# Sparse graph attention: step order of the group loop, masks kept in the adjacency buffers, four buffers, four staged quads

## The diff under test

The mask is written over the first half of the bytes of its own integer buffer, of which there are now four; a transfer may refill a buffer only once that half is packed, and the mask pass no longer waits for packing. A half is packed in the same step in which it is masked, not one half later. The staged quads are four instead of two, and a few small tiles move to make room. In the group loop VectorE begins a step with the searches of the tiles packed in the step before, and score_edges of the next group comes at the end of the step. TensorE sums the group before directly after scores_back, and packs only after max_out; finish comes after select.

```diff
@@ -51,8 +51,9 @@
     XB = 8
     NXB = T // XB
     SETS = [range(0, 8), range(8, 24), range(24, T)]
-    NA = 3
+    NA = 4
     NS = 3
+    NSTAGE = 4
     NBAND = 3
     HALVES = 2 * T
     EARLY = 24
@@ -69,16 +70,8 @@
     def masked_early(j):
         return range(early_halves(j), early_halves(j + 1))
 
-    def packed_early(j):
-        return range(max(0, early_halves(j) - 1), max(0, early_halves(j + 1) - 1))
-
     def masked_in(k):
         return range(halves_before(k), halves_before(k + 1))
-
-    def packed_in(k):
-        def upto_half(n):
-            return HALVES if n == HALVES else n - 1
-        return range(upto_half(halves_before(k)), upto_half(halves_before(k + 1)))
 
     def tiles_of(halves):
         return [h // 2 for h in halves if h % 2 == 1]
@@ -103,7 +96,7 @@
 
         rows = sb("rows", [P, T, D], f32)
         adj_sb = sb("adj_sb", [P, NA, HALF], i32)
-        mask = sb("mask", [P, NA, HALF], bf16)
+        mask = adj_sb[:, :, 0:HALF // 2].bitcast(bf16)
         slots = sb("slots", [P, NS, PG, TW], f32)
         work = sb("work", [P, 3, PG * P], f32)
 
@@ -163,8 +156,8 @@
             taken[0] += size
             return view
 
-        stage = carve([2, QUAD, TW]).rearrange("p (s i c) -> p s i c", s=2, c=TW)
-        norm, zb, th = [carve([2, 2, D]).rearrange("p (u i d) -> p u i d", u=2, d=D) for i in range(3)]
+        stage = carve([NSTAGE, QUAD, TW]).rearrange("p (s i c) -> p s i c", s=NSTAGE, c=TW)
+        zb = carve([2, 2, D]).rearrange("p (u i d) -> p u i d", u=2, d=D)
         hT = carve([2, 2 * D]).rearrange("p (u c) -> p u c", u=2)
         w_sb = carve([DK, D]).rearrange("p (k d) -> p k d", d=D)
         bias, avec = carve([D]), carve([D])
@@ -174,8 +167,9 @@
         ident = work[:, 0, 0:P]
         stats = work[:, 0, P:P + 6 * T].rearrange("p (t s) -> p t s", s=6)
         msum, mdif, var, std = [work[:, 0, P + (6 + i) * T:P + (7 + i) * T] for i in range(4)]
-        hsum, escore, epen = [work[:, 1, 2 * QUAD * i:2 * QUAD * (i + 1)].rearrange("p (s i) -> p s i", s=2)
-                              for i in range(3)]
+        hsum, escore, epen = [work[:, 0, P + 10 * T + 2 * QUAD * i:P + 10 * T + 2 * QUAD * (i + 1)]
+                              .rearrange("p (s i) -> p s i", s=2) for i in range(3)]
+        norm, th = [work[:, 1 + i, 0:4 * D].rearrange("p (u i d) -> p u i d", u=2, d=D) for i in range(2)]
 
         late = work[:, 1, :]
         g_ident, g_ones = late[:, 0:P], late[:, P:2 * P]
@@ -219,7 +213,7 @@
         th_ready = sem("th_ready")
         dotted = sem("dotted")
         staged = sem("staged")
-        stored = [sem(f"stored{i}") for i in range(2)]
+        stored = [sem(f"stored{i}") for i in range(NSTAGE)]
         adj_in = [sem(f"adj_in{i}") for i in range(NA)]
         masked = sem("masked")
         packed_ready = sem("packed_ready")
@@ -282,7 +276,7 @@
             for h in range(HALVES):
                 t = h // 2
                 if h >= NA:
-                    sp.wait_ge(masked, h - NA + 1)
+                    sp.wait_ge(packed_ready, h - NA + 1)
                 sp.dma_start(adj_sb[:, h % NA, :], adj_t[t // QUAD, t % QUAD, h % 2]).then_inc(adj_in[h % NA], 16)
 
             sp.wait_ge(count_ready, 1)
@@ -341,13 +335,13 @@
                 if j == 0:
                     pool.wait_ge(params_in, 32)
                 i = 2 * (j % 2)
-                nc.gpsimd.tensor_tensor(zb[:, j % 2, :, :], stage[:, j // 2 % 2, i:i + 2, 0:D],
+                nc.gpsimd.tensor_tensor(zb[:, j % 2, :, :], stage[:, j // 2 % NSTAGE, i:i + 2, 0:D],
                                         bias.unsqueeze(1).broadcast_to([P, 2, D]), op=ALU.add)\
                   .then_inc(zb_ready, 1)
 
             def store(q):
                 pool.wait_ge(staged, q + 1)
-                pool.dma_start(table_q[q], stage[:, q % 2, :, :]).then_inc(stored[q % 2], 16)
+                pool.dma_start(table_q[q], stage[:, q % NSTAGE, :, :]).then_inc(stored[q % NSTAGE], 16)
 
             normalise(0)
             normalise(1)
@@ -382,8 +376,8 @@
             nc.gpsimd.iota(tord[:, :], pattern=[[-QUAD * P, NQUAD], [-1, QUAD]], base=N, channel_multiplier=0,
                            allow_small_or_imprecise_dtypes=True).then_inc(consts, 1)
 
-            for i in range(2):
-                pool.wait_ge(stored[i], 16 * (NQUAD // 2))
+            for i in range(NSTAGE):
+                pool.wait_ge(stored[i], 16 * (NQUAD // NSTAGE))
             last_row = pool.alloc_register("last_row")
             pool.reg_mov(last_row, N - 1)
 
@@ -412,8 +406,6 @@
         def _(act):
             def scan(h):
                 act.wait_ge(adj_in[h % NA], 16 * (h // NA + 1))
-                if h >= NA:
-                    act.wait_ge(packed_ready, h - NA + 1)
                 nc.scalar.activation(mask[:, h % NA, :], adj_sb[:, h % NA, :], ACT.Relu,
                                      accum_out=halfdeg[:, h % 2, h // 2:h // 2 + 1]).then_inc(masked, 1)
 
@@ -425,9 +417,9 @@
             def stage_z(j):
                 q, i = j // 2, 2 * (j % 2)
                 act.wait_ge(z_psum, j + 1)
-                if i == 0 and q >= 2:
-                    act.wait_ge(stored[q % 2], 16 * (q // 2))
-                nc.scalar.copy(stage[:, q % 2, i:i + 2, 0:D], pz[j % 2].rearrange("p (i d) -> p i d", d=D))\
+                if i == 0 and q >= NSTAGE:
+                    act.wait_ge(stored[q % NSTAGE], 16 * (q // NSTAGE))
+                nc.scalar.copy(stage[:, q % NSTAGE, i:i + 2, 0:D], pz[j % 2].rearrange("p (i d) -> p i d", d=D))\
                   .then_inc(z_staged, 1)
 
             def tanh(j):
@@ -581,28 +573,28 @@
                     multiply(j + 1)
                 if j + 2 < NP:
                     turn(j + 2)
-                for h in packed_early(j):
+                for h in masked_early(j - 1):
                     pack(h)
 
             pe.wait_ge(consts, NCONST - 1)
-            pe.wait_ge(z_staged, NP)
+            pe.wait_ge(z_staged, NP - 1)
+            for h in masked_early(NP - 1):
+                pack(h)
             for k in range(FIRST, LAST + 2):
-                halves = packed_in(k)
+                halves = masked_in(k)
                 if 0 <= k <= LAST:
                     scores_back(k)
-                for h in halves[:1]:
-                    pack(h)
-                if 0 <= k <= LAST:
-                    max_out(k)
                 if k >= 1:
                     sum_edges(k - 1)
                 if k + 2 < NGRP:
                     prefix(k + 2)
-                for h in halves[1:2]:
+                if 0 <= k <= LAST:
+                    max_out(k)
+                for h in halves[:1]:
                     pack(h)
                 if k + 2 < NGRP:
                     look_up(k + 2)
-                for h in halves[2:]:
+                for h in halves[1:]:
                     pack(h)
 
             pe.wait_ge(lost_ready, 1)
@@ -744,7 +736,7 @@
                 v.drain()
                 v.tensor_tensor(escores.rearrange("p (i q) -> p q i", i=QUAD)[:, q, :], escore[:, s, :], epen[:, s, :],
                                 op=ALU.add)
-                v.tensor_tensor(stage[:, s, :, E], escore[:, s, :], epen[:, s, :], op=ALU.add).then_inc(staged, 1)
+                v.tensor_tensor(stage[:, q % NSTAGE, :, E], escore[:, s, :], epen[:, s, :], op=ALU.add).then_inc(staged, 1)
 
             def select(g):
                 n = NG * len(groups[g])
@@ -856,33 +848,31 @@
                 if j % 2 == 1:
                     scores(j // 2)
                 if j >= 1:
-                    for t in tiles_of(packed_early(j - 1)):
+                    for t in tiles_of(masked_early(j - 2)):
                         find(t)
 
             dve.wait_ge(consts, NCONST - 1)
-            for t in tiles_of(packed_early(NP - 1)):
-                find(t)
+            done = tiles_of(masked_early(NP - 2)) + tiles_of(masked_early(NP - 1))
             for k in range(FIRST, LAST + 2):
-                early, later = tiles_of(packed_in(k)[:1]), tiles_of(packed_in(k)[1:])
+                for t in done:
+                    find(t)
+                done = tiles_of(masked_in(k))
                 if 0 <= k <= LAST:
-                    score_edges(k)
                     row_max(k)
-                for t in early:
-                    find(t)
+                if k + 2 < NGRP:
+                    lay_out(k + 2)
                 if 0 <= k <= LAST:
                     less_max(k)
+                if k + 2 < NGRP:
+                    select(k + 2)
                 if k >= 1:
                     finish(k - 1)
-                if k + 2 < NGRP:
-                    lay_out(k + 2)
                 if 0 <= k + 1 < NGRP:
                     edge_rows(k + 1)
-                if k + 2 < NGRP:
-                    select(k + 2)
                 if 0 <= k <= LAST:
                     weigh(k)
-                for t in later:
-                    find(t)
+                if 0 <= k + 1 < NGRP:
```

(1 more changed line is left out.)

## The computation

```python
# x: 8192 x 256 f32, adj: 8192 x 8192 int32 (0/1, a share of 0.000488 of them ones), W: 256 x 256, a: 256 x 1
h0  = relu(layernorm(x))
inp = h0 @ W
h   = tanh(inp + b)
e   = (h @ a)[:, 0]
valid = sum(h, axis=1) != 0
mask  = (adj > 0) & valid[None, :]
scores = where(mask, e[None, :], -1e30)
w   = where(mask, exp(scores - max(scores, axis=1)), 0)
att = w / max(sum(w, axis=1), 1e-30)
out = x + att @ inp
```

## Where the time went without the edit

| quantity | value |
|---|---|
| median time, 3 runs | 1084.77 us |
| profiled execution, time / span | 1086.17 / 1084.3 us |
| busy PE / weight load | 727.2 us (67%) / 484.7 us (45%) |
| busy DVE / ACT / POOL | 584.8 (54%) / 524.7 (48%) / 442.4 us (41%) |
| granted TensorE clock, mean | 0.791 |
| HBM traffic | 308 GB/s over the span |
| chain that ended last | PE 32%, DVE 25%, DMA 15%, issue 11% |

### One profiled run, no edit

One profiled execution on the slowest core, in us unless ns is written; L12 is line 12 of the kernel. 1 busy time (PEld: TensorE's weight loads), 2 busy tenths in 40 slices (PEclk: granted clock), 3 DMA queues, 4 the chain that ended last, 5 costly groups with the idle time before them and its releaser, 6 DMA issues.

```text
span 1084.3 us, 11761 instructions
## 1 busy us (share of the span) xinstructions
PE 727.2 (67%) x3469; PEld 484.7 (45%) x3524; DVE 584.8 (54%) x2259; ACT 524.7 (48%) x456; POOL 442.4 (41%) x461
## 2 busy tenths in 40 slices
PE   3675767565567866767766767567678667687664
PEld 2453444332345544445444445444455444454453
DVE  4744453346464655555745556655536555557633
ACT  1456566486564634535643545545446445355100
POOL 5533333325344454444444444544434544444520
PEclk8887888877777877878977878878778778789767
DMA  9785797699999897887987978987978978787210
GB/s 349 290 310 220 268 347 270 235 344 425 411 415 355 329 412 293 332 308 283 368 346 282 362 271 319 414 318 277 357 269 335 406 284 335 302 292 284 58 39 21
DMA packets 43649, 328.97 MB, mean 303 GB/s; under 512 B 10070, under 2 KB 10862, under 8 KB 27200
## 3 DMA queue, kind: packets, MB, share of 16 engines
q1 hardware_dynamic: 21168, 277.36, 65.6%
q0 software_dynamic: 17664, 42.45, 10.9%
q10 hardware_dynamic: 4752, 8.39, 2.0%
HBM read 317.51 MB, written 16.84 MB: 308 GB/s over the span
## 4 chain that ended last, share of the span: by engine, by line
PE 32%; DVE 25%; DMA 15%; issue 11%; DVEq 7%; POOL 5%; ACT 4%; ACTq 0%; POOLq 0%
PE pz L551 11%; PE pT L570 10%; PE packed L501 9%; DMA table<-slots 8%; DMA slots<-table,idx 6%; POOL slots L396 4%; DVE work L767 4%; DVE work L822 3%; DVE vals L650 3%; ACT mask L417 2%; DVE band L806 1%; DVE rows L834 1%; DVE edge L756 1%; DVE ekey L759 1%; DVE band L802 1%
## 5 line engine op out<-in xcount | busy, mean ns | idle before, releaser
L417 ACT ACTIVATE mask<-adj_sb 128x4096 bf16<-128x4096 int32 x128 | 462.7, 3615 | 348.5 <-PE packed L501 305.0
L396 POOL DMA_INDIRECT slots<-table,idx x320 | 350.2, 1094 | 466.9 <-DVE idx L761 379.1
L501 PE MATMUL packed<-mask,shifts 128*128 128x512 bf16 x969 | 292.7, 453 | 25.3 <-ACT mask L417 19.4
L551 PE MATMUL pz<-which_e,work 128*128 128x16 f32 x640 | 131.6, 356 | 186.5 <-DVE which_e L773 186.5
L551 PEld LDWEIGHTS pz<-which_e,work 128*128 128x128 f32 x640 | 128.1, 307 | 201.9 <-DVE which_e L773 201.9
L501 PEld LDWEIGHTS packed<-mask,shifts 128*128 128x128 bf16 x1024 | 114.1, 116 | 168.4 <-issue 74.5
L570 PE MATMUL pT<-slots,work 128*128 128x257 f32 x640 | 165.1, 416 | 1.8 <-DVE work L822 1.8
L570 PEld LDWEIGHTS pT<-slots,work 128*128 128x128 f32 x640 | 132.2, 212 | 22.5 <-DVE work L822 2.4
L650 DVE MAX8 vals<-packed 128x8 f32<-128x256 f32 x256 | 91.1, 419 | 41.6 <-PE packed L501 41.6
L524 PE MATMUL pz<-slots 128*128 128x256 f32 x256 | 77.2, 455 | 32.7 <-DVE slots L729 22.0
L344 POOL TENSOR_TENSOR slots<-slots 128x512 f32<-128x512 f32 x32 | 39.1, 1222 | 134.0 <-ACT slots L430 134.0
(11 more groups left out here) (98 smaller groups left out, 636.3 us busy)
## 6 DMA issues: line engine op xcount, KB each, us to landing
adj_sb<-in_adj_dram SPq DMA_DIRECT2D x128, 2048.0 KB, 10.3
table<-slots POOLq DMA_DIRECT2D x16, 516.0 KB, 6.9
rows<-in_x_dram SPq DMA_DIRECT2D x8, 1024.0 KB, 13.4
out_dram<-rows ACTq DMA_DIRECT2D x31, 256.0 KB, 5.3
slots<-table,idx POOLq DMA_INDIRECT x320
slots<-in_L_gnn_W_dram SPq DMA_DIRECT2D x1, 256.0 KB, 5.2
out_dram<-rows ACTq DMA_DIRECT2D x2, 128.0 KB, 1.9
slots<-in_L_gnn_b_dram SPq DMA_DIRECT2D x1, 128.0 KB, 7.6
```

Source lines behind the costliest of these rows:

```text
L396: pool.indirect_dma_start(out=slots[0:used, g % NS, i, :], out_offset=None, in_=table[:, :], in_offset=bass.IndirectOffsetOnAxis(ap=idx[0: ...
L417: nc.scalar.activation(mask[:, h % NA, :], adj_sb[:, h % NA, :], ACT.Relu, accum_out=halfdeg[:, h % 2, h // 2:h // 2 + 1]).then_inc(masked, 1)
L501: last = nc.tensor.matmul(packed[p][n][:, :], shifts[:, i * NBLK // 2 + j, :], mask[:, h % NA, j * BW + n * BANK:j * BW + (n + 1) * BANK], ...
L551: last = nc.tensor.matmul(es[:, i // NG, :], back[g % 2][:, i, :], which_e[:, i, :], start=(i % NG == 0), stop=(i % NG == NG - 1))
```

## Timing with the edit

The kernel now needs 16.3% less time.

The kernel takes 907.07 us (median of 4 runs, 900.11 to 912.27) against 1082.72 us (4 runs, 1080.51 to 1086.35) for the kernel before: a ratio of 0.8371, 95% interval [0.8306, 0.8436].

What follows compares the result with a forecast made beforehand. It took the hand-over order between engines to bound the steady stretch, with transfers capping the gain. From 1084.8 us it took 60 (loop, about 80 less 20 given back) and 20 (staged quads): about 1005, rounded to 1008 us, range 962 to 1062.

Steps and rivals of the forecast that it cites:

- the transfers would set the new pace of the loop: Group loop: transfers stop the gain from the shorter compute chain, at 23.4 us per group instead of 26.
- the cap put on the transfers' share: Group loop: share rises from 0.84 to the 0.94 reached before, 23.2 us per group, taken as 23.4; about 80 us less.
- the price put on sharing buffers: Group loop: with four shared buffers a transfer waits for packing instead of the mask pass; some 20 us given back.
- the staged quads, counted at 20 us: First 200 us: four quads remove ScalarE's 52.7 us wait for the table store; about 20 us counted, as adjacency transfers also run.
- Rounding (3 us): Whole-kernel sum: about 1005 us rounded up to 1008 for lost overlap.
- a group takes about 26 us: Steady stretch, 400 to 1000 us: some 23 groups pass, about 26 us each.
- The other side that the prediction named: Group loop: bunched packing fills all four buffers, share 0.84 to 0.78, group 28 us, about 1125 us; slower given 0.10.
- hiding TensorE's 5.8 us wait for which_e and VectorE's 4.1 us wait for the scores: Each group: early score_edges and searches during scoring hide most of both waits; 6 us or more of compute chain goes.
- the last 84 us stay: End of the kernel: a chain of waits with transfer share 0.21, forecast to stay unchanged.

## Review

### Why the prediction was right in direction and wrong in size

The prediction was 1008 us (range 962 to 1062), 77 us of gain; measured were 907 us and a gain of 176 us. The main cause of the outcome is the new order of steps in the group loop, and in it mainly TensorE's: with the whole old order put back, and all buffers left as changed, the kernel took 1032.6 us instead of 907.1 and a group 24.5 us instead of 20.3. With only TensorE's packing and max_out put back ahead of the sum and the prefix it took 984.5 us, 77 of the 125 us. With only score_edges and row_max put back ahead of VectorE's searches it took 931.9 us, 25 of the 125. The second cause is the four staged quads: with two, the kernel took 953.2 us, 46 us more.

**That the transfers would set the new pace of the loop: right.** Their share went from 0.84 to 0.98. With a quarter of the adjacency left out of the transfers the kernel took 863.0 us and a group 18.9 us, so transfers bind by 1.4 us per group and no more.

**The three steps that failed.** The forecast gain was 77 us and the two traces differ by 177. Of the 100 us between them, 50 come from the cap put on the transfers' share, 20 from the price put on sharing buffers, and 29 from the staged quads, counted at 20 us where the first part became 49 shorter. Rounding (3 us) and the end behind the last weigh (2 us the other way) make up the rest.

**That transfers would reach no more than the share of 0.94 seen earlier in the kernel: wrong.** It was 0.97 to 0.98 from 200 to 800 us. Nor was 0.94 a ceiling before. It is the mean from 210 to 400 us, and in the later part of that stretch the kernel before had already reached 0.97, with 389 GB/s (0.95 from 300 to 400 us, behind the first weigh):

```profile
250.00:400.00 150.00, 99.74 (x506) 63.13 (x515) 84.67 (x318) 86.12 (x53) 71.76 (x67) 0.76 0.97 389
```

The gain per group was forecast as 2.6 us (26 to 23.4) and is 4.05 us. Over 32 groups that is 130 us, where the forecast had 80. At a full share the sum would have come close: 24.4 x 0.84 = 20.5 us per group, and 20.3 were measured. A share of 0.98 alone would make it 20.9; the bytes moved rose a little more (331 to 398 GB/s from 300 to 800 us, 20%) than the share did (0.85 to 0.98, 15%).

**That a group takes about 26 us: wrong, but it cancels.** The prediction seems to have divided the 600 us from 400 to 1000 by the 23 waits on which_e in it. A wait is listed only when an engine did idle, so it doesn't count groups; the starts of weigh, one per group, give 780.1/32 = 24.4 us. With 24.4 in place of 26 the forecast's cap gives 24.4 x 0.84/0.94 = 21.8 us, again 2.6 us less, so this error made the forecast period too long but hardly touched the forecast gain.

**That sharing buffers would give back 20 us: wrong.** With three integer and three mask buffers again the kernel took 916.5 us, not less than 907.1. ScalarE's 284 us of waiting for packing had looked like a shortage of buffers. It came with the old order: with the new order and those six buffers, in which ScalarE has to wait for packing just as before, such waits came to 3.4 us from 300 to 800 us, where the kernel before had 221.5. With the old order and the four shared buffers a group took 24.5 us, as before the change. The other side that the prediction named (bunched packing fills all buffers and the share falls to 0.78) did not occur: the share was 0.98.

**That four quads save about 20 us: right in mechanism, mis-sized.** They save 46 us (953.2 us with two quads), close to the 53 us that ScalarE was seen waiting for the table store, and were counted at 20. The prediction discounted this because the adjacency transfers fill the same part of the run. They had room: over 50 to 200 us the share was 0.74 to 0.82 before, and 0.88 to 1.01 after.

**That the gain in the chain would come from hiding TensorE's 5.8 us wait for which_e and VectorE's 4.1 us wait for the scores: mostly wrong.** The size, 6 us or more of chain in a group, was nearly right: from 24.4 us to the 18.9 us of the kernel with fewer bytes it is 5.5. But that was luck in part, since most of it came by another path. With the scores put back ahead of the searches, VectorE waited 107 us for them in 500 us, but its wait for the prefix fell from 67.8 to 16.6 us in the same stretch and its wait for the gathered rows from 19.5 to 2.4, and the group grew by only 0.5 us. What the prediction didn't see is that the packing and max_out stood ahead of the sum and the prefix in TensorE's queue. With these two put back alone, from 300 to 800 us VectorE waited 138.7 us for that prefix instead of 67.8, TensorE 46.0 us for the band afterwards instead of 1.5, and 31.6 us for the row maxima instead of 0.4. Moved behind max_out, the packing fills the hole in which TensorE would wait for the band. The 77 us for both moves are the larger part; packing and max_out were not moved one by one.

**That the last 84 us stay: nearly right.** From the start of the last mask pass to the end it was 81.3 us before and 72.0 us after.

The two parts taken alone, 77 and 25 us, leave 23 of the 125 us. An estimate for this: the changed loop is bound by transfers at 20.3 us, and its engines alone need about 18.9 us (a group's time with a quarter of the adjacency not transferred), so each part put back first uses up 1.4 us unseen. Counted from 18.9 us the parts cost 4.0 us (22.9) and 1.9 us (20.8) per group, 5.9 together, and the whole old order 5.6 (24.5). By that nothing sizeable is left for the other moves (finish behind select, no lag between mask and packing); none of these was tried alone.

### What to carry to other kernels

Where engines run fixed queues that wait for each other, put bulk work that nobody waits for soon into the hole in which its engine will wait anyway, and the short operation that another engine needs ahead of it. A wait by itself doesn't tell what removing it brings, because the next one may open behind it. Count the period of a loop from the first and last start of an instruction that runs once per step, never from a number of waits. When the transfers' share is below 1 in the kernel at hand, don't take the mean of an earlier stretch as its ceiling: look for the highest share in that kernel, work out the floor at a full share too, and ask an experiment with fewer bytes how far behind it the engines are.

### What the runs showed of the hardware that was not expected

The core's transfers held a share of 0.98 at 398 GB/s over hundreds of microseconds, and up to 430 GB/s in a fortieth of the span, though 0.84 and 323 GB/s had looked busy:

```profile
GB/s 334 428 399 282 368 430 323 423 426 419 335 415 353 365 418 407 401 415 377 413 400 404 410 414 347 407 409 408 415 382 415 405 335 420 397 412 275 60 33 25
```

The Trainium skill, page "DMA: Bandwidth & Descriptors", section Specifications, gives a fabric ceiling of 435 GB/s and a limit of about 358 GB/s for HBM per core, which it works out as half of what a memory stack gives to two cores. This trace agrees with the first as a ceiling (430 at most) and goes above the second, with one core at work.

Transfers took longer to land though more bytes were moved per microsecond: the median from issue to landing of an adjacency half went from 10.3 to 13.5 us, that of an output store from 5.3 to 10.7 us. Neither the number of adjacency buffers nor the rate explains this. With the old order and four buffers an adjacency half took 10.4 us, with the new order and three integer buffers 12.8. An output store took 2.6 us in the former kernel, at 320 GB/s on the mean of the span, and 9.6 us in the one with a quarter of the adjacency left out, at 306. What delays a store was not tried.

The order of steps also decides which matmuls run at which clock. Three stretches of the changed kernel (the clock is the third number from the end), of the scores, the sum and the packing in one group:

```profile
501.00:505.00 4.00, 4.00 (x21) 4.00 (x19) 3.11 (x17) 2.03 (x2) 3.09 (x4) 0.50 1.03 425
505.00:511.50 6.50, 6.50 (x22) 5.38 (x22) 1.02 (x7) 3.75 (x3) 1.75 (x2) 0.67 1.01 417
512.60:518.40 5.80, 5.80 (x35) 2.57 (x34) 5.10 (x18) 2.67 (x3) 1.50 (x2) 1.00 0.98 380
```

The scores run at 0.50, that is 1.2 GHz; before them TensorE had packed only briefly after an idle time of 3.42 us. The sum right behind them averages 0.67, and the packing runs at 1.00, 2.4 GHz. With packing and max_out put back ahead of the sum, it was the packing that ran at the low level (8 matmuls in 3.62 us, against 1.89 us) and the sum at the full one (4.59 us, against 6.63). The granted clock in these two stretches of that kernel is 0.51 (509.6 to 513.2 us) and 1.00 (513.5 to 518.0 us). Over the whole kernel the sum's matmuls went from 165.1 to 203.9 us busy and the packing's from 292.7 to 246.6 us; with the whole old order and the new buffers they were 165.3 and 282.4 us. So the early place of the sum costs it clock, and the packing gets back about as much.
